# Attention with a mixture of experts on eight cores: the routing weights go from SBUF to SBUF, and part of the experts' elementwise work changes engine

### What is the reference?

```python
# x: (4, 1024, 128); 16 heads of 8; 8 experts with 256 hidden units, the best 2 of each token are used
def attn(x):
    q, k, v = heads(x @ wq.T), heads(x @ wk.T), heads(x @ wv.T)
    qf, kf = elu(q) + 1, elu(k) + 1
    denom = sum(qf * sum(kf, tokens)) + 1e-6
    return merge((qf @ (kf^T v)) / denom) @ wo.T + bo
def ffn(x):
    top_logits, top_idx = top_k(x @ router_w.T, 2)
    combine = scatter(softmax(top_logits), top_idx)          # (tokens, 8), zero but for two
    hmid = gelu(einsum('th,efh->etf', x, w1) + b1)
    y = einsum('etf,ehf->eth', hmid, w2) + b2
    return einsum('eth,te->th', y, combine)
x = x + attn(layernorm(x))
out = x + ffn(layernorm(x))
```

### What was edited?

Four copies of combine are made side by side, so that its transpose fills all 128 partitions with four copies of its 32 rows. Each of 32 loads (8 experts, 4 tiles of tokens) then takes the four copies of one row in SBUF, and spreads each over 32 partitions of combine_all. The store to memory and the eight loads from it are gone. The transpose stands behind the first chunk of expert 2. ScalarE makes hidden_hi of all 16 chunks. Four of the 16 subtractions go from VectorE to GpSimd, which reads the whole gelu of these chunks from SBUF. Nine warm-up products of TensorE become seven, and some steps of the attention stage change their order. Two products write to other PSUM columns, which the cut diff leaves out.

```diff
@@ the names
-    WARM = 9
+    WARM = 7
+    COPIES = 4
+    LO_ON_POOL = [(2, 1), (3, 1), (4, 1), (5, 1)]
-    HI_ON_DVE = [(2, 1), (4, 1), (6, 1)]
-        combine = sb("combine", [P, E, OWN])
-        combineT = sb("combineT", [E * OWN, P])
+        combine = sb("combine", [P, COPIES, E, OWN])
+        combineT = sb("combineT", [P, P])
+        hidden = sb("hidden", [P, len(LO_ON_POOL), HW])
-        combine_dram = nc.dram_tensor("combine_dram", [E * OWN, P], F32, kind="Internal").ap()
...
@@ SyncE
             sp.wait_ge(s["combT_done"], 1)
-            sp.dma_start(combine_dram, combineT[:, :]).then_inc(s["comb_stored"], 16)
-            sp.wait_ge(s["comb_stored"], 16)
             for e in range(E):
-                rows = combine_dram[e * OWN:(e + 1) * OWN, :].rearrange("(o j) p -> o (j p)", o=1)
-                sp.dma_start(combine_all[:, e, :], rows.broadcast_to([P, HW])).then_inc(comb_in[e], 16)
+                for j in range(OWN):
+                    row = combineT[e * OWN + j::E * OWN, :].unsqueeze(1).broadcast_to([COPIES, P // COPIES, P])
+                    sp.dma_start(combine_all[:, e, cols(j)], row).then_inc(comb_in[e], 16)
@@ GpSimd, behind its splitting of the weights
-            for e in range(E - 2):
-                (the addition of weighted_y of expert e to acc)
+            def lo(i, c):
+                pool.wait_ge(s["gelu_done"], i * FC + c + 1)
+                g.tensor_tensor(hidden_lo[:, i, c, :], hidden[:, LO_ON_POOL.index((i, c)), :], hidden_hi[:, i, c, :].bitcast(F32), ALU.subtract)\
+                    .then_inc(s["lo_pool"], 1)
+            def add(e):
+                (the same addition)
+            lo(2, 1)
+            lo(3, 1)
+            add(0)
+            lo(4, 1)
+            add(1)
+            lo(5, 1)
+            for e in range(2, E - 2):
+                add(e)
@@ ScalarE: the copy of wkc moves behind scales(0), the copy of cr behind exp_keys(3); and
             def gelu(i, c):
-                if (i, c) not in HI_ON_DVE:
-                    A.activation(hidden_hi[:, i, c, :], h, ACT.Gelu, bias=bias).then_inc(s["hi_act"], 1)
-                A.activation(h, h, ACT.Gelu, bias=bias).then_inc(s["gelu_done"], 1)
+                A.activation(hidden_hi[:, i, c, :], h, ACT.Gelu, bias=bias).then_inc(s["hi_done"], 1)
+                whole = hidden[:, LO_ON_POOL.index((i, c)), :] if (i, c) in LO_ON_POOL else h
+                A.activation(whole, h, ACT.Gelu, bias=bias).then_inc(s["gelu_done"], 1)
@@ VectorE: qfT moves ahead of the copy of woc; and
-            V.scalar_tensor_tensor(combine[:, :, :].rearrange("p e j -> p j e"), tanh_gaps[:, :, :], 1.0, chosen,
-                                   ALU.add, ALU.mult).then_inc(s["combine_done"], 1)
+            for r in range(COPIES):
+                last = V.scalar_tensor_tensor(combine[:, r, :, :].rearrange("p e j -> p j e"), tanh_gaps[:, :, :], 1.0, chosen,
+                                              ALU.add, ALU.mult)
+            last.then_inc(s["combine_done"], 1)
...
-                dve.wait_ge(comb_in[e], 16)
+                dve.wait_ge(comb_in[e], 16 * OWN)
...
             lo(2, 0)
-            hi(2, 1)
-            lo(2, 1)
             lo(3, 0)
-            lo(3, 1)
             weigh(0)
             lo(4, 0)
-            hi(4, 1)
             weigh(1)
-            lo(4, 1)
             lo(5, 0)
             weigh(2)
-            lo(5, 1)
             lo(6, 0)
             weigh(3)
-            hi(6, 1)
             lo(6, 1)
@@ TensorE, attention
-            pe.wait_ge(s["small_in"], 16)
             pe.wait_ge(s["wqvc_done"], 1)
-            T.matmul(cr_ps, center, smalls_sb[:, ROUTER:ROUTER + E], start=True, stop=True).then_inc(s["cr_ps_done"], 1)
+            ones_first(q_ps[:, :])
             keys(2)
             keys(3)
-            pe.wait_ge(s["cr_done"], 1)
-            ones_first(q_ps[:, :])
+            pe.wait_ge(s["small_in"], 16)
+            T.matmul(cr_ps, center, smalls_sb[:, ROUTER:ROUTER + E], start=True, stop=True).then_inc(s["cr_ps_done"], 1)
             T.matmul(q_ps[:, :], wqc, xsT[:, 0:HW], start=False, stop=True).then_inc(s["q_ps_done"], 1)
             key_input_sum(0)
-            T.matmul(woc_ps, wo_sb, center_router[:, :], start=True, stop=True).then_inc(s["woc_ps_done"], 1)
             key_input_sum(1)
             key_input_sum(2)
             key_input_sum(3)
+            pe.wait_ge(s["cr_done"], 1)
+            T.matmul(woc_ps, wo_sb, center_router[:, :], start=True, stop=True).then_inc(s["woc_ps_done"], 1)
@@ TensorE, experts: in hidden_products
-                    if i >= 3:
-                        pe.wait_ge(s["lo_done"], (i - 3) * FC + c + 1)
+                    if i >= 3 and (i - 3, c) in LO_ON_POOL:
+                        pe.wait_ge(s["gelu_done"], (i - 3) * FC + c + 1)
+                    elif i >= 3:
+                        wait_lo(pe, i - 3, c)
                     from_upper(i, c, t)
                     last = from_rest(i, c, t)
                     if t.stop == HW:
                         last.then_inc(s["h_done"], 1)
+                    if (i, c) == (2, 0):
+                        pe.wait_ge(s["combine_done"], 1)
+                        T.transpose(combT_ps, combine[:, :, :, :].rearrange("p r e j -> p (r e j)"), ident[:, :]).then_inc(s["combT_ps_done"], 1)
...
             T.matmul(x1T_ps[:, :], w_x1T[:, :], qsT[:, :], start=True, stop=True).then_inc(s["x1T_done"], 1)
-            pe.wait_ge(s["combine_done"], 1)
-            T.transpose(combT_ps, combine[:, :, :].rearrange("p e j -> p (e j)"), ident[:, :]).then_inc(s["combT_ps_done"], 1)
             pe.wait_ge(s["w1_lo_done"], 2)
+            pe.wait_ge(s["logits_done"], 2)
             hidden_products(2, cols(0, OWN))
```

More of the change, by code:

```diff
@@ L135, in attention_moe_program @@
         wqc, wvc = wqvc[:, 0:D], wqvc[:, D:2 * D]
-        wkc_ps, wqvc_ps, cr_ps = bank[5][:, 0:D], bank[5][:, D:3 * D], bank[5][:, 3 * D:3 * D + E]
+        wkc_ps, wqvc_ps, cr_ps = bank[5][:, 0:D], bank[5][:, D:3 * D], bank[6][:, 2 * P + D:2 * P + D + E]
         xT_ps = [bank[b][:, 0:2 * P] for b in (3, 6, 1, 0)]
@@ L149, in attention_moe_program @@
         top8, at_least, above, gap1, key8, chosen = [scratch[:, n] for n in range(6)]
-        combT_ps = bank[7][0:E * OWN, 0:P]
+        combT_ps = bank[7][:, 0:P]
         h_ps = [[bank[1], bank[2]], [bank[5], bank[0]], [bank[6], bank[3]]]
@@ L164, in attention_moe_program @@
             xn2T_done xn2_hi_done xn2_lo_done logits_done
-            route gaps_done tanh_done combine_done combT_ps_done combT_done comb_stored
+            route gaps_done tanh_done combine_done combT_ps_done combT_done
             w1_lo_done w2_lo_done
-            h_done gelu_done hi_act hi_dve lo_done y_done weighed added added_half halves_first halves_second out_stored""".split()
+            h_done gelu_done hi_done lo_dve lo_pool y_done weighed added added_half halves_first halves_second out_stored""".split()
         s = {n: sem(n) for n in NAMES}
@@ L187, in chunk, with nth, wait_lo @@
             return slice((e * FC + c) * P, (e * FC + c + 1) * P)
-        HI_ON_DVE = [(2, 1), (4, 1), (6, 1)]
[L192 to L197, removed]
+        def nth(i, c, on_pool):
+            return sum(((k in LO_ON_POOL) == on_pool) for k in chunks if k <= (i, c))
+        def wait_lo(eng, i, c):
+            on_pool = (i, c) in LO_ON_POOL
+            eng.wait_ge(s["lo_pool" if on_pool else "lo_dve"], nth(i, c, on_pool))
         def upper_w1(eng, copy, n):
@@ L305, in _ @@
             token_columns(1)
-            act.wait_ge(s["wkc_ps_done"], 1)
-            A.activation(wkc[:, :], wkc_ps, ACT.Copy).then_inc(s["wkc_done"], 1)
             def scales(h):
@@ L322, in _ @@
             scales(0)
+            act.wait_ge(s["wkc_ps_done"], 1)
+            A.activation(wkc[:, :], wkc_ps, ACT.Copy).then_inc(s["wkc_done"], 1)
             token_columns(2)
@@ L329, in _ @@
             exp_keys(1)
+            exp_keys(2)
+            exp_keys(3)
             act.wait_ge(s["cr_ps_done"], 1)
             A.activation(center_router[:, D:WX], cr_ps, ACT.Copy).then_inc(s["cr_done"], 1)
-            exp_keys(2)
-            exp_keys(3)
             act.wait_ge(s["q_ps_done"], 1)
@@ L439, in _ @@
             key_features(3)
+            dve.wait_ge(s["exp_q_done"], 1)
+            V.scalar_tensor_tensor(qfT[:, :], exp_q[:, :], 1.0, q_ps[:, :], ALU.min, ALU.max).then_inc(s["qf_done"], 1)
             dve.wait_ge(s["woc_ps_done"], 1)
             V.tensor_copy(woc_router[:, :], woc_ps).then_inc(s["woc_done"], 1)
-            dve.wait_ge(s["exp_q_done"], 1)
-            V.scalar_tensor_tensor(qfT[:, :], exp_q[:, :], 1.0, q_ps[:, :], ALU.min, ALU.max).then_inc(s["qf_done"], 1)
             dve.wait_ge(s["ksum_done"], 1)
@@ L532, in _ @@
             dve.wait_ge(s["tanh_done"], 1)
-            V.scalar_tensor_tensor(combine[:, :, :].rearrange("p e j -> p j e"), tanh_gaps[:, :, :], 1.0, chosen,
```

(17 more changed lines are left out.)

### Where does the old version spend its time?

One profiled execution on the slowest core, in us unless ns is written; L12 is line 12 of the kernel. 1 busy time (PEld: TensorE's weight loads), 2 busy tenths in 40 slices (PEclk: granted clock), 3 DMA queues, 4 the chain that ended last, 5 costly groups with the idle time before them and its releaser, 6 DMA issues.

```text
span 53.8 us, 793 instructions; the slowest of 8 cores (50.8 to 53.8 us)
## 1 busy us (share of the span) xinstructions
PE 46.1 (86%) x230; PEld 38.0 (71%) x230; DVE 34.3 (64%) x111; ACT 29.7 (55%) x64; POOL 31.0 (58%) x45
## 2 busy tenths in 40 slices
PE   2999999999997984869999999999999999995000
PEld 2997688887695973569995757787778777893000
DVE  3506912375560335775974996988999999955910
ACT  4500197086332189598099999999989296000000
POOL 1900007989999999999999000001875590888200
PEclk9999999999999999995579999999999999999965
DMA  0699799891000000000000006699993000000040
GB/s 0 158 295 211 201 305 341 293 323 79 0 0 6 12 0 0 0 0 0 0 0 6 12 0 24 78 152 373 405 404 123 0 12 0 0 0 0 0 170 25
DMA packets 2356, 5.39 MB, mean 100 GB/s; under 512 B 272, under 2 KB 944, under 8 KB 2096
## 3 DMA queue, kind: packets, MB, share of 16 engines
q1 hardware_dynamic: 2352, 5.34, 34.5%
HBM read 5.06 MB, written 0.28 MB: 99 GB/s over the span
## 4 chain that ended last, share of the span: by engine, by line
PE 48%; DVE 16%; DMA 13%; issue 7%; POOL 6%; ACT 2%; POOLq 1%; DVEq 0%
DMA combine_all<-combine_dram 10%; PE bank L601 8%; DVE hidden_lo L543 6%; POOL acc L287 5%; DVE weighted_y L550 5%; PE bank L635 4%; PE bank L617 4%; PE bank L642 3%; PE bank L711 3%; PE bank L629 3%; DMA combine_dram<-combineT 3%; PE bank L715 3%; PE bank L712 2%; DVE hidden_hi L538 2%; PE bank L604 2%
## 5 line engine op out<-in xcount | busy, mean ns | idle before, releaser
L287 POOL TENSOR_TENSOR acc<-acc,weighted_y 128x512 f32<-128x512 f32 x6 | 7.8, 1294 | 11.2 <-DVE weighted_y L550 11.0
L383 ACT ACTIVATE hidden_hi<-bank,smalls_sb 128x512 fp32r<-128x512 f32 x13 | 9.6, 742 | 2.8 <-PE bank L715 2.8
L384 ACT ACTIVATE bank<-bank,smalls_sb 128x512 f32<-128x512 f32 x16 | 11.1, 719 | 0.0
L543 DVE TENSOR_TENSOR hidden_lo<-bank,hidden_hi 128x512 fp32r<-128x512 f32 x16 | 10.4, 680 | 0.8 <-ACT bank L384 0.6
L262 POOL TENSOR_TENSOR w_lo<-w_sb,w_hi 128x512 fp32r<-128x512 f32 x8 | 10.2, 1272 | 0.6
L711 PE MATMUL bank<-xn_hi,w_hi 128*128 128x512 f32 (+1 forms) x20 | 8.1, 406 | 0.6 <-ACT xn_hi L373 0.6
L712 PE MATMUL bank<-xn_hi,w_lo 128*128 128x512 f32 (+1 forms) x20 | 7.5, 377 | 0.0
L715 PE MATMUL bank<-xn_lo,w_hi 128*128 128x512 f32 (+1 forms) x20 | 7.5, 382 | 0.0
L550 DVE SCALAR_TENSOR_TENSOR weighted_y<-bank,smalls_sb,combine_all 128x512 f32<-128x512 f32 (+1 forms) x9 | 6.1, 688 | 0.9 <-PE bank L743 0.7
L740 PE MATMUL bank<-hidden_hi,w_lo 128*128 128x512 f32 (+1 forms) x18 | 6.5, 369 | 0.0
L739 PE MATMUL bank<-hidden_hi,w_hi 128*128 128x512 f32 (+1 forms) x18 | 6.5, 369 | 0.0
(11 more groups left out here) (117 smaller groups left out, 81.2 us busy)
## 6 DMA issues: line engine op xcount, KB each, us to landing
combine_all<-combine_dram SPq DMA_DIRECT2D x8, 256.0 KB, 6.6
w_sb<-w1T SPq DMA_DIRECT2D x1, 1024.0 KB, 8.2
w_sb<-w2T SPq DMA_DIRECT2D x1, 1024.0 KB, 10.5
x_sb<-x_tok SPq DMA_DIRECT2D x1, 512.0 KB, 3.6
out<-acc SPq DMA_DIRECT2D x2, 128.0 KB, 1.7
w_attn_sb<-w_attn SPq DMA_DIRECT2D x1, 192.0 KB, 4.1
smalls_sb<-smalls SPq DMA_DIRECT2D x1, 80.0 KB, 4.5
wk_sb<-wkT SPq DMA_DIRECT2D x1, 64.5 KB, 3.4
```

Of the source, the lines that this page charges most:

```text
L287: g.tensor_tensor(acc[:, :], acc[:, :], weighted_y[:, e, :], ALU.add).then_inc(s["added"], 1)
L383: A.activation(hidden_hi[:, i, c, :], h, ACT.Gelu, bias=bias).then_inc(s["hi_act"], 1)
L384: A.activation(h, h, ACT.Gelu, bias=bias).then_inc(s["gelu_done"], 1)
L543: V.tensor_tensor(hidden_lo[:, i, c, :], h_ps[i % 3][c][:, :], hidden_hi[:, i, c, :].bitcast(F32), ALU.subtract)\
```

### How long did it take before?

| what | us |
|---|---|
| time, median of 3 runs | 55.94 (55.24 to 56.67) |
| the profiled execution: its own time | 55.49 |
| the profiled execution: span of its slowest core, core 5 | 53.8 |
| spans of the eight cores | 50.8 to 53.8 (core 7: 53.7) |
| busy on core 5: TensorE, VectorE, GpSimd, ScalarE | 46.1, 34.3, 31.0, 29.7 |
| share of the chain that ended last: TensorE, VectorE, DMA, GpSimd | 48%, 16%, 13%, 6% |
| GpSimd's additions waited for weighted_y | 11.0 |
| mean granted TensorE clock, core 5; core 7 | 0.946; 0.975 |

### What was expected?

The slowest core bounds, by TensorE, then GpSimd's serial additions. Profiled core: -0.5 + 0.7 - 0.2 - 0.4 = -0.4 us; core waiting for its load about -1.4; slowest gains some 0.8: 55.1 us, range 53.9 to 56.7.

### Faster or slower?

The edit cost 37.2% of the run time.

| | before | after |
|---|---|---|
| time, median | 56.16 us (4 runs) | 76.92 us (4 runs, 75.8 to 77.13) |
| ratio, 95% interval | | 1.372 (1.320 to 1.425) |
| span of the profiled core (core 5 in both) | 53.8 us | 75.4 us |
| spans of the eight cores | 50.8 to 53.8 us | 71.8 to 75.4 us |

A forecast was written before the change was run, and what follows sets the result against it.

The forecast's parts named there:

- the price of a load: Loads of combine: 32 issues at 0.52 us take about 16 us; the last lands near 48, used at 48.3.
- The strongest way to slower: Loads: small packets or crowded queue stretch issues to 0.65 us, last lands past 52, about 59 us; chance of slower 0.22.
- The front: Start of TensorE's work: two fewer warm-up products -0.5 us, woc's product moved behind the key sums -0.2 us.
- The middle: Transpose of combine behind expert 2's products, about 0.7 us later; TensorE's wait for lo(0,1) grows: +0.7 us.
- The tail: End: VectorE loses seven operations, ScalarE takes three more; GpSimd's fifth addition starts somewhat sooner: -0.4 us.
- The late first load: First load arrives near 34 us instead of 36.6, removing a 1.0 us VectorE wait on another slow core.
- the forecast of 0.8: Whole kernel: the slowest core gains some 0.8 us, for a time of 55.1 us.

### Why was the prediction wrong?

The prediction was a time of 55.1 us, with a range of 53.9 to 56.7 us; measured were 76.92 us, ratio 1.372 (1.320 to 1.425).

**The main cause.** Spreading combine from SBUF to SBUF takes 32 loads that come 1.23 us apart, 39.5 us in all, where eight loads from memory were issued in 4.1 us. The last of them lands at 71.4 us of the span; in the kernel before, the last addition of the whole kernel began at 50.8 us. With the store to memory and its eight loads put back, and nothing else undone, the kernel took 54.97 us; with these loads alone put into the kernel before it took 76.78 us. A good part of the 1.23 us comes from where the rows lie: with the four rows of an expert moved 8 partitions apart, and nothing else changed, the loads came 0.98 us apart and the kernel took 67.84 us.

**The step that failed** was the price of a load. The prediction took 0.52 us, the pace at which the eight loads from memory were issued, and multiplied it by 32: 16 us, last landing near 48 us, just in time. That pace is what the queue needs to hand a load over, and it holds only as long as the DMA engines take the load off its hands. Nothing was set down for how long the engines need for one load. The strongest way to slower that was named, an issue of 0.65 us and a time of 59 us, saw a crowded queue, but at half of its size, and as a cost of the issue itself.

The runs take the 1.23 us apart. Each row of the table is the changed kernel with another source for the loads; the distance is the steady one where it is steady, else the mean over all 32 loads. All but the first and the change itself were run once.

| what each of the 32 loads reads, 64 KB in 128 packets | loads apart | DMA share | time |
|---|---|---|---|
| 16 rows, 8 partitions apart | 0.64 us | 0.43 | 56.61 us |
| 124 different rows (124 packets), each once | 0.80 us | 0.30 | 62.09 us |
| one row, the expert's four rows 8 partitions apart | 0.89 us | 0.76 | 65.92 us |
| four rows, the expert's rows 8 partitions apart | 0.98 us | 0.25 | 67.84 us |
| four rows, the expert's rows adjacent (the change) | 1.23 us | 0.25 | 76.92 us |
| two rows, the expert's rows adjacent | 1.63 us | 0.15 | 88.56 us |
| one row, the expert's rows adjacent | 1.84 us | 0.71 | 100.27 us |

- *The issue itself.* With 16 source rows it takes 0.60 us, and 0.04 us pass between two. With 32 of them, even the fastest form, which moves other data than combine, is behind the eight loads from memory: 56.61 against 54.97 us.
- *Few engines.* A load with four source rows keeps the DMA share at 0.25, and 124 rows, which sixteen engines cannot share evenly but four can, keep it at 0.30. If it is four engines in both, each needed about 26 ns a packet with the 124 rows, 0.80 us a load. The Trainium skill, DMA: Bandwidth & Descriptors, section "Why a DMA increments its semaphore by 16 and not by 1", states that a transfer runs on the largest number of engines, up to 16, that divides the slowest dimension above size one of both patterns. The shares agree in the main: 0.25 for four rows and 0.71 for one row, whose size-one dimension is passed over; 0.15 for two rows and 0.30 for 124 lie somewhat above two and four sixteenths. With the expert's rows apart, many engines (one source row, share 0.76) instead of four took the loads only from 0.98 to 0.89 us.
- *Rows that share a way out of SBUF.* Loads in flight together that read the four adjacent rows of one expert hold each other up. Moving an expert's rows 8 partitions apart, and changing nothing else, took the loads from 1.23 to 0.98 us and the kernel from 76.92 to 67.84 us; with one source row for each load, from 1.84 to 0.89 us and from 100.27 to 65.92 us. The Trainium skill, SBUF — State Buffer, section "Door 1: The DMA port swizzle", states that four adjacent partitions, and those 32 further on, share one of 16 ports at about 27 GB/s. The traces agree: with one source row for each load and the expert's rows adjacent, 64 KB took 2.4 to 2.6 us between the short gaps, 25 to 27 GB/s. Four copies of a row, 32 partitions apart, are by that map on two ports, an estimated 1.2 us for 64 KB at that page's rate, where 1.23 us were measured.

The order in which these are taken off sets how the loss is shared among them, so the differences in the table are not a sum of independent prices. Open is why four copies with the expert's rows apart need 0.98 us and not 0.80. The copies are still read, and their targets written, 32 partitions apart; that was not tried by itself.

**The front** (two warm-up products fewer and a reordered product, forecast at -0.7 us): the direction was right, the size is not settled. With the loads from memory put back, the last attention product began 1.35 us earlier on core 7 than before and 1.74 us on core 5, but only 0.5 us in the mean of the eight cores, and 0.66 us later on core 4, in one profiled execution of each kernel. Part of core 5's gain is the clock and not the change: before, its granted clock was 0.90 from 20 to 25 us and 0.75 from 25 to 30 us.

**The middle** (a later transpose and a longer wait of TensorE at expert 3, forecast at +0.7 us): right in kind and near in size. With the loads from memory put back, the waits for hidden_lo came to 1.39 us on core 7, against 0.51 before, so +0.9, and alike on the other cores; but as two waits (0.72 and 0.67) and not as one that grew.

**The tail** (forecast at -0.4 us, as VectorE and ScalarE were to keep up better): wrong. On core 7 with the loads from memory put back, the last addition began 2.43 us after the last output product began (50.43 and 48.00 us), against 2.14 before (50.76 and 48.62), and about 0.3 us more on the other cores as well. GpSimd did catch up, but before its last two additions it then waited 0.48 us for VectorE to weigh an output, where it had not waited before. Of the 1.35 us that core 7's front had gained, 0.33 reached the last addition.

**The late first load** (forecast: it comes near 34 us, and a wait of 1.0 us goes away): wrong. The first expert's four loads were issued at 28.4 to 30.8 us, but the last of them reached VectorE only at 36.1 us, after a wait of 1.61 us. It is the same step again: the time was in moving the data, not in the issues.

**The rest of the change as a whole.** The forecast of a small gain holds only with the loads taken out of it: 54.97 against 55.97 us, ratio 0.984 (0.976 to 0.991). That this 1.0 us is near the forecast of 0.8 is in part luck: the middle and the tail together came out 0.9 us worse than forecast, and the front made up for it by an amount that differs from core to core.

### What carries over to other kernels?

Price a transfer by two numbers, the time to issue it and the time that the engines need to move it, and look at the DMA share while it runs: here a flat 0.25, in loads with four source rows, went with a queue that stood still behind them. When a few rows in SBUF are to be spread over all partitions, look at how many source rows a load has, and at whether the rows that are read at the same time lie side by side. Many small loads in series have to be set against the last moment at which the last of them is needed; here eight loads by way of memory, 1.4 us for the store to land included, were faster than every form of the 32 that was tried.

### What did the runs show of the hardware that was not expected?

- Rows on the four adjacent partitions of one expert, read by loads that are in flight together, are slower than rows 8 partitions apart: 1.84 against 0.89 us a load of 64 KB with one source row, 1.23 against 0.98 with four.
- A load with one source row kept the DMA share at 0.71 and was still slower (1.84 us) than one with four source rows at a share of 0.25 (1.23 us): a busy share does not say that data moves fast (32 against 48 GB/s between 30 and 40 us of the span).
- Packets of 512 B between two places in SBUF took about 26 ns each on an engine in two different forms: 1.63 us for 64 of them with two source rows, 0.80 us for 31 with 124 rows, if two and four engines were at work, which is what the shares of 0.15 and 0.30 come near to. With the four adjacent rows of the change it was 38 ns.
- An issue of 64 KB from SBUF to SBUF with 16 source rows took 0.60 us of the queue, while the median of the eight 256 KB loads from memory was 0.43 us.
